# Graph convolution after a bitonic sort: six sign passes replaced by two-way compares, and the cell columns prepared six batches later

## The chip, the cores and the metric

The kernel runs on one core of a Trainium2 chip. The metric is the device time of one launch in microseconds (us). TensorE is called PE here, VectorE DVE, ScalarE ACT, GpSimd POOL and SyncE SP, as the profile calls them. POOL's indirect DMAs gather one row of a table in DRAM per partition.

## The reference, cut to what matters

```python
def gcn_conv(x, W, b, src, dst, n):
    h = x @ W
    deg = jnp.zeros((n,), h.dtype).at[dst].add(1.0) + 1.0
    dinv = jax.lax.rsqrt(deg)
    norm = dinv[src] * dinv[dst]
    agg = jax.ops.segment_sum(h[src] * norm[:, None], dst, num_segments=n)
    return agg + h * (dinv * dinv)[:, None] + b
...
h = gcn_conv(emb, W1, b1, src, dst, NTOKEN)      # 18750 nodes, 64 -> 128
nodes = gcn_conv(h, W2, b2, src, dst, NTOKEN)    # 300000 edges, 128 -> 64
return nodes[input.reshape(-1)].reshape(b_, l_, NINP)
```

The edges are random, so both layers gather rows by source and sum them by destination.

## The kernel before

**Sort.** The edges are packed into keys of 32 bits, 2560 per partition, which lie in the two halves `k_a` and `k_b` of the tile `keys`. A bitonic sort orders them. The list `steps`, built once, holds the steps; DVE walks through it. An "exchange" step reads one half and writes the other with two instructions, a minimum (L1284) and a maximum (L1285), each over 1280 pairs per partition. Each step waits until the step before it is complete. Within a merge round `k` a bitonic sort needs half of its blocks to go up and half to go down. The kernel gets that by a "sign" step (L1293): all 2560 keys are multiplied by +1 or -1 from the table `sgn_t`, so that every exchange may put the minimum low. Rounds 1 to 7 lie within a row, and each begins with such a sign step, seven in all. From round 8 on, PE transposes the keys between exchanges (L937) and the signs are applied while the transposed keys come back from PSUM. Meanwhile PE and ACT prepare the node table in 19 groups (`weigh`); the first six groups stand ahead of the first transpose in PE's order.

**Layers.** After the sort, each of the two layers runs through 466 batches of four "cells" (pairs of a window of sources and a window of destinations). For a batch, DVE builds one-hot tiles of the destinations (L1557, four instructions) and, every second batch, one-hots of the sources (L1462, `s_build`); PE gathers by matmul (L989) and scatters by matmul (L1054). DVE may build batch j once PE is through with batch j-2. Edges of the last 33 node blocks don't fit in cells. They are taken as "items", 128 edges each: POOL fetches their source rows into a ring of 18 slots, `zring` (L684), and PE adds them with a one-hot (L1541 on DVE, L1020 on PE). There are 700 items over the 466 batches of a layer, 1.5 for each. An item may be fetched into a slot once PE has used the item 18 places before it.

**Preparing cells.** The 1862 cells are listed in 15 columns of 128, numbered `g`. In layer 0 each column is prepared just ahead of its use, in three parts on DVE:

- `begins(g)` (L1360 to L1362) waits for a fetch of sorted rows, `rank_rows(g)` (POOL, L639), and works out where each cell begins;
- `sources(g)` (L1372 to L1377), four batches later, waits for a fetch of the cells, `cell_rows(g)` (POOL, L648), which itself needs `begins(g)`;
- `targets(g)` (L1383, L1384), two batches after that, takes what PE transposed.

`prep_at(g)` sets the batch of `begins(g)`: 2 + 4(g-1), so batch 2 for the second column, 6 for the third, 54 for the last. POOL's order is written out ahead: the dictionary `between` puts each of these two fetches in front of an item. The place is the first item of the batch concerned plus the 18 of the ring. POOL issues everything in that order; a wait holds up all that stands behind it.

**After the columns** follows a chain of 17 list steps on DVE, every fourth batch, and at its end a flag (L1455), all counted in batches from the last column (`PREPARED`, `LIST_AT`). Twelve late slices (`LATE`) are added in later batches, from `LISTED + 4` on, every 25 batches.

Of the kernel before, what the change touches and what calls it, by code (L numbers as in the profile page):

```python
# [5 lines left out]
ALU = mybir.AluOpType  # L6
# [7 lines left out]
P = 128  # L14
# [21 lines left out]
CHUNKS, SB = 5, 16  # L36
COLS = (1 << SB) // P
ALL = CHUNKS * COLS
# [33 lines left out]
RING = 18  # L72
# [9 lines left out]
def gcn_program(nc, r_input, emb, w1, b1, w2, b2, edges, out):  # L82
# [8 lines left out]
    with ctx:  # L91
# [37 lines left out]
        k_a, k_b = keys[:, 0:ALL], keys[:, ALL:2 * ALL]  # L129
# [7 lines left out]
        sgn_t = sb("sgn_t", [P, 7, P], BF16)  # L137
        sgn_l = sb("sgn_l", [P, SB - 7, COLS], BF16)
# [29 lines left out]
        base = sb("base", [P, GT + 1], F32)  # L168
# [71 lines left out]
        iotas = sem("iotas")  # L240
# [15 lines left out]
        k_stage = sem("k_stage")  # L256
# [92 lines left out]

        steps = [("sign", 0, k_b, k_a, 0, ALL, 0)]
        turns = []
        done, cur, other = 1, k_a, k_b
        CUT = 3 * COLS

        def cut_last():
# [3 lines left out]
            return done + (0 if cut else 2)  # L361

        for k in range(1, SB + 1):
            if 1 < k < 8:
                steps.append(("sign", k - 1, cur, other, done, ALL, 0))
                done, cur, other = done + 1, other, cur
            for bit in range(k - 1, -1, -1):
                fresh = k >= 8 and bit in (k - 1, 6)
                if fresh:
                    done = cut_last()  # L370
                    turns.append((done, cur, CHUNKS))
                    cur, other = other, cur
                    steps.append(("from_l" if bit == k - 1 else "from_t", k, None, cur, 0, ALL, CUT))
                steps.append(("exchange", 1 << (bit - 7 if bit >= 7 else bit), cur, other, 0 if fresh else done, ALL,
                              CUT if fresh else 0))
                done, cur, other = done + (4 if fresh else 2), other, cur
        for k in range(SB + 1, SB + 4):
            done = cut_last()
            turns.append((done, cur, CHUNKS if k == SB + 1 else 4))
            cur, other = other, cur  # L380
            steps.append(("units", k, None, cur, 0, FOUR, 0))
            fresh = True
            if k == SB + 3:
                steps.append(("meet", k, cur, other, 0, ALL, 0))
                done, cur, other = done + 2, other, cur
                fresh = False
            for stride in [COLS << n for n in range(min(k - SB, 2) - 1, -1, -1)]:
                steps.append(("exchange", stride, cur, other, 0 if fresh else done, FOUR, 0))
                done, cur, other = done + 2, other, cur
                fresh = False  # L390
            wide = ALL if k == SB + 3 else FOUR
            for stride in [1 << n for n in range(SB - 8, -1, -1)]:
                steps.append(("exchange", stride, cur, other, done, wide, 0))
                done, cur, other = done + 2, other, cur
            done = cut_last()
            turns.append((done, cur, wide // COLS))
            cur, other = other, cur
            steps.append(("from_t", k, None, cur, 0, wide, CUT))
            for n in range(6, -1, -1):
                steps.append(("exchange", 1 << n, cur, other, 0 if n == 6 else done, wide, CUT if n == 6 else 0))  # L400
                done, cur, other = done + (4 if n == 6 else 2), other, cur
# [15 lines left out]
        def close_batch(sl):  # L417
            return (CELLS * (sl + 1) - 1) // BT

        LISTED, LIST_STEP, LATE_STEP = 150, 4, 25  # L420
        LATE = [sl for sl in range(SPE) if close_batch(sl) - 3 < LISTED]

        def planned(layer):
# [28 lines left out]
        FIRST_ITEM = [[sum(len(now) for now in plan[:j]) for j in range(NB + 1)] for plan in PLAN]  # L452
# [29 lines left out]
        TILES = -(-EDGES // P)  # L482

        def prep_at(g):
            return 2 + 4 * (g - 1)

        def prep_steps(j):
            return [(name, g) for g in range(1, GT) for name, after in (("begin", 0), ("rel", 4), ("dst", 6))
# [125 lines left out]
        def _(pool):  # L614
# [3 lines left out]
                      allow_small_or_imprecise_dtypes=True).then_inc(iotas, 1)  # L618
            pool.iota(cell[:, :], pattern=[[P, GT + 1]], base=0, channel_multiplier=1).then_inc(iotas, 1)
            pool.iota(zbase[:, :], pattern=[[P, ZB]], base=ZOFF + ZB0 * P, channel_multiplier=0,  # L620
                      allow_small_or_imprecise_dtypes=True).then_inc(iotas, 1)
            for k in range(SB):
                dst, bits, q = (sgn_t[:, k, :], 7, k) if k < 7 else (sgn_l[:, k - 7, :], SB - 7, k - 7)
                pattern = [[0, 1 << (bits - 2 - q)], [1, 2], [1, 2]] if q < bits - 1 else [[1, 2]]
                if k == 0:
                    pattern[2] = [0, 2]
                if q:
                    pattern = pattern + [[0, 1 << q]]
                pool.iota(dst, pattern=[d for d in pattern if d[1] > 1], base=0, channel_multiplier=0,
                          allow_small_or_imprecise_dtypes=True).then_inc(iotas, 1)  # L630
# [31 lines left out]
            for layer in range(2):  # L662
# [6 lines left out]
                        pool.wait_ge(tab1_out[n], 16 * TAB1[n])  # L669
                between = {}  # L670
                if layer == 0:
                    for g in range(1, GT):
                        for at, what in ((prep_at(g) - 2, rank_rows), (prep_at(g) + 1, cell_rows)):
                            between.setdefault(FIRST_ITEM[0][max(at, 0)] + RING, []).append((what, g))
                listed = layer > 0
                for i, (kind, blk, n) in enumerate(ITEMS[layer]):
                    for what, g in between.get(i, []):
# [438 lines left out]
        def _(dve):  # L1116
# [3 lines left out]
            at = [0]  # L1120
# [58 lines left out]
            low = k_a[:, 0:EC].bitcast(I32)  # L1179
# [55 lines left out]

            link(dve.tensor_scalar(odd_i[:, :], it_y[:, 0:1], 1, None, ALU.bitwise_and))
            link(dve.tensor_copy(odd[:, :], odd_i[:, :]))
            dve.wait_ge(iotas, 5 + SB)
            link(dve.tensor_scalar(sgn_t[:, 6, :], sgn_t[:, 6, :], odd[:, 0:1], None, ALU.add))
            for sgn in (sgn_t, sgn_l):  # L1240
                link(dve.tensor_scalar(sgn[:, :, :], sgn[:, :, :], 1.0, -2.0, ALU.is_equal, ALU.mult))
                link(dve.tensor_scalar(sgn[:, :, :], sgn[:, :, :], 1.0, None, ALU.add))

# [44 lines left out]
            for what, k, src, dst, before, wide, cut in steps:  # L1288
                if before:
                    dve.wait_ge(k_stage, before)  # L1290
                if what == "sign":
                    a, b = (x.rearrange("p (g j) -> p g j", j=P) for x in (src, dst))
                    dve.tensor_tensor(b, a, sgn_t[:, k:k + 1, :].to_broadcast([P, ALL // P, P]), ALU.mult).then_inc(k_stage, 1)  # L1293
                elif what == "exchange":
                    for lo, up in ((0, cut), (cut, wide)) if cut else ((0, wide),):
                        if came:
# [161 lines left out]
            for layer in range(2):  # L1458
# [90 lines left out]
                for j in range(NB):  # L1549
# [4 lines left out]
                    for c in range(j * BT, min((j + 1) * BT, ST)):  # L1554
                        t = c % BT
# [51 lines left out]
                with dve.If(many >= 1):  # L1607
# [47 lines left out]
                    with dve.Fori(0, ALL) as t:  # L1655
# [13 lines left out]
                        s = dve.value_load(xspan[0:1, 0:1], min_val=0, max_val=PADB - 1)  # L1669
# [45 lines left out]
```

## Time and profile before

| | us |
|---|---|
| median of three runs | 3635.78 (3633.93 to 3636.93) |
| the profiled execution, its own time | 3641.68 |
| its span, first to last instruction | 3639.8 |
| edges, degrees, keys (up to the first sort step) | 0 to 389.7 |
| sort | 389.7 to 1040 |
| cell and item lists, ahead of the layers | 1040 to 1070 |
| layers 0 and 1, then the output | 1070 to 3640 |

The stages come from the timeline of DVE. The times of single instructions are of the profiled execution, which took 5.9 us longer than the median, 1.9 us of it outside the span.

### The profile page before, as it was taken

To read this page: it belongs to the slowest core of one execution; us is meant where nothing else is said; L and a number is where in the kernel's file an instruction comes from. 1 tells how busy PE (TensorE), PEld (TensorE's weight loads), DVE (VectorE), ACT (ScalarE), POOL (GpSimd) and SP (SyncE) were. 2 spreads that over 40 slices of the span, in tenths; PEclk is the share of its full clock that TensorE was granted. 3 is DMA by queue.
4 is the path that set the end of the run, shared out by engine and by line. 5 is a ranking of instruction groups with operands and counts; after the bars stand their busy time and mean duration, and the time that the engine had idled before them with its cause. 6 is when DMAs were issued, how large, how long until landed. Compare 5 with 4: busy or idle time off the path is not lost.

```text
span 3639.8 us, 74778 instructions
## 1 busy us (share of the span) xinstructions
PE 2650.7 (73%) x27730; PEld 2445.0 (67%) x27730; DVE 3015.5 (83%) x8656; ACT 1342.3 (37%) x3124; POOL 1933.9 (53%) x1717
## 2 busy tenths in 40 slices
PE   5999444442127888999999996999999999991000
PEld 4887222321126788999999996999999999991000
DVE  9999999999968899999999995899898889992000
ACT  4776211221134334444444442444444444440000
POOL 2000000000027666777787773777777777786776
PEclk9999565665559999999999998999999999996555
DMA  3000000000013333434444445344334344447310
GB/s 85 0 0 0 18 13 13 18 13 9 0 41 88 86 90 85 97 98 102 98 99 102 97 100 140 94 99 98 99 99 99 98 96 102 100 98 289 54 27 12
DMA packets 202648, 269.00 MB, mean 74 GB/s; under 512 B 99119, under 2 KB 111704, under 8 KB 202039
## 3 DMA queue, kind: packets, MB, share of 16 engines
q1 hardware_dynamic: 147912, 185.41, 17.0%
q0 software_dynamic: 54416, 79.31, 12.1%
q8 instruction: 203, 3.33, 0.4%
q14 instruction: 117, 0.96, 0.1%
HBM read 213.38 MB, written 52.14 MB: 73 GB/s over the span
## 4 chain that ended last, share of the span: by engine, by line
PE 46%; DVE 36%; POOL 10%; issue 5%; DMA 2%; SPq 1%; ACT 1%; POOLq 0%; DVEq 0%
PE ps L1054 16%; PE ps L989 16%; PE ps L871 9%; DVE keys L1284 7%; DVE oh L1557 7%; DVE keys L1285 7%; DVE keys L1462 4%; POOL out L739 3%; POOL arena L730 3%; POOL zring L684 3%; DVE zoh L1541 2%; PE ps L1020 2%; PE ps L1025 1%; PE ps L937 1%; DVE arena L1468 1%
## 5 line engine op out<-in xcount | busy, mean ns | idle before, releaser
L989 PE MATMUL ps<-arena,keys 128*128 128x192 bf16 x11184 | 1932.9, 247 | 49.4 <-DVE oh L1557 20.4
L1054 PE MATMUL ps<-steps_oh,oh 128*128 128x192 bf16 x11172 | 1927.5, 247 | 0.0
L684 POOL DMA_INDIRECT zring<-table,sidx x1400 | 1626.5, 1162 | 561.1 <-issue 355.2
L830 ACT ACTIVATE steps_oh<-ps 128x384 bf16<-128x384 f32 x1864 | 913.5, 490 | 1268.8 <-PE ps L989 1265.8
L989 PEld LDWEIGHTS ps<-arena,keys 128*128 128x128 bf16 x11184 | 1099.8, 98 | 58.7 <-DVE oh L1557 27.8
L1054 PEld LDWEIGHTS ps<-steps_oh,oh 128*128 128x128 bf16 x11172 | 1097.5, 98 | 6.1 <-issue 0.3
L1557 DVE TENSOR_SCALAR oh<-io_h,dl 128x384 bf16<-128x384 int16 x3724 | 968.5, 321 | 27.9 <-PE ps L1054 27.1
L1462 DVE TENSOR_SCALAR keys<-keys,lanes 128x1024 bf16<-128x1024 int16 x1398 | 598.3, 482 | 20.1 <-DMA keys<-srel 14.1
L639 POOL DMA_INDIRECT arena<-line,row_i x16 | 15.6, 973 | 1030.5 <-DVEq L1348 1025.9
L937 PE MATMUL ps<-ident,keys 128*128 128x128 f32 x464 | 101.2, 412 | 313.3 <-DVE keys L1285 308.8
L1541 DVE TENSOR_SCALAR zoh<-io_h,dl 128x128 bf16<-128x128 int16 x1172 | 261.9, 264 | 77.5 <-PE ps L1054 74.4
L937 PEld LDWEIGHTS ps<-ident,keys 128*128 128x128 f32 x464 | 93.0, 222 | 329.6 <-DVE keys L1285 324.7
L1284 DVE TENSOR_TENSOR keys<-keys 128x1280 f32<-128x1280 f32 (+4 forms) x233 | 278.9, 1197 | 17.4 <-ACT keys L801 9.6
L1020 PE MATMUL ps<-zring,zoh 128*128 128x192 bf16 x1172 | 214.5, 249 | 89.5 <-DVE oh L1557 83.7
L1285 DVE TENSOR_TENSOR keys<-keys 128x1280 f32<-128x1280 f32 (+4 forms) x233 | 277.6, 1191 | 0.0
L758 ACT ACTIVATE steps_oh<-colf,arena 128x128 bf16<-128x128 f32 x784 | 240.4, 389 | 78.9 <-PE ps L871 78.8
L1135 DVE TENSOR_TENSOR oh<-iorep,arena 128x1024 bf16<-128x1024 bf16 (+1 forms) x392 | 262.7, 755 | 0.4 <-DVE arena L1185 0.4
L871 PE MATMUL ps<-oh 128*128 128x147 bf16 x1568 | 231.1, 314 | 0.3 <-DVE oh L1135 0.3
L871 PEld LDWEIGHTS ps<-oh 128*128 128x128 bf16 x1568 | 173.2, 118 | 40.9 <-DVE oh L1135 17.7
L1020 PEld LDWEIGHTS ps<-zring,zoh 128*128 128x128 bf16 x1172 | 101.8, 98 | 127.1 <-DVE oh L1557 119.5
L801 ACT ACTIVATE keys<-ps 128x512 f32<-128x512 f32 x70 | 41.5, 597 | 311.0 <-PE ps L937 310.8
L730 POOL DMA_INDIRECT arena<-nodes,oidx x130 | 122.7, 943 | 56.4 <-issue 56.4
(249 smaller groups left out, 1659.8 us busy)
## 6 DMA issues: line engine op xcount, KB each, us to landing
keys<-srel SPq DMA_DIRECT2D x466, 256.0 KB
out<-zring SPq DMA_DIRECT2D x1, 25600.0 KB, 72.9
zring<-table,sidx POOLq DMA_INDIRECT x1400
table<-arena SPq DMA_DIRECT2D x19, 384.0 KB, 2.8
table<-sgn_l SPq DMA_DIRECT2D x38, 144.0 KB
nodes<-arena SPq DMA_DIRECT2D x38, 96.0 KB
arena<-in_L_rec_edge_index SPq DMA_DIRECT2D x2, 1171.5 KB, 6.5
arena<-nodes,oidx POOLq DMA_INDIRECT x130
```

The lines of the kernel that those rows point to most:

```text
L684: pool.indirect_dma_start(out=zring[:, i % RING, :], out_offset=None, in_=rows_of, in_offset=bass.IndirectOffsetOnAxis(ap=sidx[:, col:col ...
L830: act.activation(grow[:, j % 2, h * 2 * ROW:(h + 1) * 2 * ROW], pg[h][:, 0:2 * ROW], ACT.Copy).then_inc(evac, 1)
L871: mm = pe.matmul(bank[:, 0:BLOCKS], lane[:, t // TT, :, t % TT] if steps is None else stp[:, t, :], blk[:, t // TT, :, t % TT], start=Fals ...
L989: mm = pe.matmul(pg[t // 2][:, t % 2 * ROW:(t % 2 + 1) * ROW], s_oh[:, j // 2 % 2, k, e:e + P], xtab[:, (w * WIN + k) * ROW:(w * WIN + k + ...
L1020: pe.matmul(pz[:, 0:ROW], zoh[:, u, :], zring[:, u, :], start=False, stop=(n == (ZT if blk < ZB - 1 else ZLAST) - 1)).then_inc(zmm, 1)
L1054: mm = pe.matmul(sums(sl, k), dwin[:, j % 2, t, k * P:(k + 1) * P], grow[:, j % 2, t * ROW:(t + 1) * ROW], start=False, stop=(w == CELLS - ...
L1135: dve.tensor_tensor(o.rearrange("p (s j t) -> p s j t", s=HH // TT, t=TT), iorep[:, 0:m, :].unsqueeze(1).to_broadcast([P, HH // TT, m, TT] ...
L1284: dve.tensor_tensor(b[:, :, 0, :], a[:, :, 0, :], a[:, :, 1, :], ALU.min).then_inc(k_stage, 1)
L1285: dve.tensor_tensor(b[:, :, 1, :], a[:, :, 0, :], a[:, :, 1, :], ALU.max).then_inc(k_stage, 1)
L1462: made = dve.tensor_scalar(s_oh[:, p % 2, k, :], srow[:, p % 2, :], lanes[:, k:k + 1], None, ALU.is_equal)
L1541: dve.tensor_scalar(zoh[:, place[item], :], io_h[:, 0:P], dl[:, col:col + 1], None, ALU.is_equal)
L1557: made = dve.tensor_scalar(dwin[:, j % 2, t, :], io_h[:, off:off + SUP * P], dl[:, c:c + 1], None, ALU.is_equal)
```

## The change

There are three edits. First, rounds 1 to 6 of the sort lose their sign steps; their exchanges become "two ways" steps of four instructions, which write minimum and maximum the one way round in one half of the blocks and the other way round in the other half. The sign step of round 7 stays. Six of the seven rows of `sgn_t` are neither made (POOL) nor converted (DVE). Second, `prep_at(g)` becomes 8 + 4(g-1): each column but the first is prepared six batches later, and with it the list steps, the flag and, by `LISTED`, the late slices. Third, the two fetches for a column stand at another place among POOL's items.

```diff
-        steps = [("sign", 0, k_b, k_a, 0, ALL, 0)]
+        steps = []
...
-        done, cur, other = 1, k_a, k_b
+        done, cur, other = 0, k_b, k_a
...
-            if 1 < k < 8:
+            if k == 7:
                 steps.append(("sign", k - 1, cur, other, done, ALL, 0))
                 done, cur, other = done + 1, other, cur
             for bit in range(k - 1, -1, -1):
+                if k < 7:
+
+                    steps.append(("two ways", (1 << bit, 1 << (k - 1 - bit)), cur, other, done, ALL, 0))
+                    done, cur, other = done + 4, other, cur
+                    continue
...
-        LISTED, LIST_STEP, LATE_STEP = 150, 4, 25
+        LISTED, LIST_STEP, LATE_STEP = 156, 4, 25
...
-            return 2 + 4 * (g - 1)
+            return 8 + 4 * (g - 1)
...
                         for at, what in ((prep_at(g) - 2, rank_rows), (prep_at(g) + 1, cell_rows)):
-                            between.setdefault(FIRST_ITEM[0][max(at, 0)] + RING, []).append((what, g))
+                            between.setdefault(min(FIRST_ITEM[0][at] + RING, at * 17 // 10), []).append((what, g))
...
-            for sgn in (sgn_t, sgn_l):
+            for sgn in (sgn_t[:, 6:7, :], sgn_l):
...
+                elif what == "two ways":
+                    stride, n = k
+                    a, b = (x.rearrange("p (g d m t s) -> p g d m t s", d=2, m=n, t=2, s=stride) for x in (src, dst))
+                    for d in range(2):
+                        low, high = a[:, :, d, :, 0, :], a[:, :, d, :, 1, :]
+                        dve.tensor_tensor(b[:, :, d, :, d, :], low, high, ALU.min).then_inc(k_stage, 1)
+                        dve.tensor_tensor(b[:, :, d, :, 1 - d, :], low, high, ALU.max).then_inc(k_stage, 1)
```

DVE's order at the start of the sort, round 1 and the first rows of round 2. Before (L1293 is a sign step, L1284 and L1285 an exchange):

```order
L1253 TENSOR_SCALAR onesf<-ident 128x128
L1293 TENSOR_TENSOR keys<-keys,sgn_t 128x2560
L1284 TENSOR_TENSOR keys<-keys 128x1280
L1285 TENSOR_TENSOR keys<-keys 128x1280
L1293 TENSOR_TENSOR keys<-keys,sgn_t 128x2560
L1284 TENSOR_TENSOR keys<-keys 128x640x2
```

The first round and the first row of the second in the changed kernel (L1307 is a minimum, L1308 a maximum):

```order
L1261 TENSOR_SCALAR onesf<-ident 128x128
L1307 TENSOR_TENSOR keys<-keys 128x640
L1308 TENSOR_TENSOR keys<-keys 128x640
L1307 TENSOR_TENSOR keys<-keys 128x640
L1308 TENSOR_TENSOR keys<-keys 128x640
L1307 TENSOR_TENSOR keys<-keys 128x320x2
```

The sign rows are gone, and each exchange has become four rows of half the size.

POOL's order at the start of layer 0, before (L684 fetches items, L639 is `rank_rows` and L648 `cell_rows`, here of columns 1, 2 and the first of 3):

```order
L684 DMA zring<-table,sidx 128x192 x18
L639 DMA arena<-line,row_i 128x128
L684 DMA zring<-table,sidx 128x192 x4
L648 DMA arena<-line,begin 128x192
L684 DMA zring<-table,sidx 128x192 x2
L639 DMA arena<-line,row_i 128x128
L684 DMA zring<-table,sidx 128x192 x4
L648 DMA arena<-line,begin 128x192
L684 DMA zring<-table,sidx 128x192 x2
L639 DMA arena<-line,row_i 128x128
```

The same place in the changed kernel, where the three lines are L692, L646 and L655:

```order
L692 DMA zring<-table,sidx 128x192 x10
L646 DMA arena<-line,row_i 128x128
L692 DMA zring<-table,sidx 128x192 x5
L655 DMA arena<-line,begin 128x192
L692 DMA zring<-table,sidx 128x192 x2
L646 DMA arena<-line,row_i 128x128
L692 DMA zring<-table,sidx 128x192 x5
L655 DMA arena<-line,begin 128x192
L692 DMA zring<-table,sidx 128x192
L646 DMA arena<-line,row_i 128x128
```

The first rank fetch stands behind 10 items where it stood behind 18, and the first cell fetch behind 15 where it stood behind 22. Further on the pattern of 8 rows for a column (6 items, 2 fetches) becomes one of 8 or 9 (6 or 7 items, 2 fetches). Ahead of the last rank fetch, `rank_rows(14)`, there are 98 items and 26 fetches in the changed order, and 96 and 26 in the order before.

DVE's order at the start of layer 0 before: batches 0, 1 and 2, then `begins(1)` (L1360, L1362):

```order
L1462 TENSOR_SCALAR keys<-keys,lanes 128x1024 x3
L1541 TENSOR_SCALAR zoh<-io_h,dl 128x128
L1557 TENSOR_SCALAR oh<-io_h,dl 128x384 x4
L1462 TENSOR_SCALAR keys<-keys,lanes 128x1024 x3
L1541 TENSOR_SCALAR zoh<-io_h,dl 128x128 x2
L1557 TENSOR_SCALAR oh<-io_h,dl 128x384 x4
L1541 TENSOR_SCALAR zoh<-io_h,dl 128x128
L1557 TENSOR_SCALAR oh<-io_h,dl 128x384 x4
L1360 TENSOR_SCALAR k_e,inside<-arena,lowest 128x128
L1362 TENSOR_SCALAR begin<-row_f,inside 128x1
```

The changed kernel, from batch 7 on, where L1477, L1556 and L1572 are the one-hots and L1375, L1377 `begins(1)`:

```order
L1477 TENSOR_SCALAR keys<-keys,lanes 128x1024 x3
L1556 TENSOR_SCALAR zoh<-io_h,dl 128x128 x2
L1572 TENSOR_SCALAR oh<-io_h,dl 128x384 x4
L1556 TENSOR_SCALAR zoh<-io_h,dl 128x128
L1572 TENSOR_SCALAR oh<-io_h,dl 128x384 x4
L1375 TENSOR_SCALAR k_e,inside<-arena,lowest 128x128
L1377 TENSOR_SCALAR begin<-row_f,inside 128x1
```

`begins(1)` stood behind the one-hots of batch 2 and now stands behind those of batch 8; batches 3 to 7 have no preparation between them.

## Rows read from the trace of the kernel before

**Rows 1.** Page, DVE's busy tenths in 40 slices of the span.

```profile
DVE  9999999999968899999999995899898889992000
```

**Rows 2.** Page, the chain that ended last, shares of the span by line.

```profile
PE ps L1054 16%; PE ps L989 16%; PE ps L871 9%; DVE keys L1284 7%; DVE oh L1557 7%; DVE keys L1285 7%; DVE keys L1462 4%; POOL out L739 3%; POOL arena L730 3%; POOL zring L684 3%; DVE zoh L1541 2%; PE ps L1020 2%; PE ps L1025 1%; PE ps L937 1%; DVE arena L1468 1%
```

**Rows 3.** DVE's timeline, start of the sort: start us, us, operation.

```profile
389.72 2.82 DVE L1293 TENSOR_TENSOR keys<-keys,sgn_t 128x2560 f32<-128x2560 f32 x1 [0.15 <-DVE onesf L1253]
392.58 1.49 DVE L1284 TENSOR_TENSOR keys<-keys 128x1280 f32<-128x1280 f32 x1
393.99 1.49 DVE L1285 TENSOR_TENSOR keys<-keys 128x1280 f32<-128x1280 f32 x1
395.51 2.83 DVE L1293 TENSOR_TENSOR keys<-keys,sgn_t 128x2560 f32<-128x2560 f32 x1
```

**Rows 4.** DVE's timeline, a divided exchange of round 7.

```profile
489.71 0.95 DVE L1285 TENSOR_TENSOR keys<-keys 128x768 f32<-128x768 f32 x1
490.58 0.69 DVE L1284 TENSOR_TENSOR keys<-keys 128x512 f32<-128x512 f32 x1
491.18 0.69 DVE L1285 TENSOR_TENSOR keys<-keys 128x512 f32<-128x512 f32 x1
```

**Rows 5.** Groups by form, 380 to 494 us: busy us, mean ns.

```profile
L1284 DVE TENSOR_TENSOR keys<-keys 128x1280 f32<-128x1280 f32 x27 | 40.3, 1492 | 0.9
L1293 DVE TENSOR_TENSOR keys<-keys,sgn_t 128x2560 f32<-128x2560 f32 x7 | 19.8, 2825 | 0.4 <-DVE onesf L1253 0.2
...
L1241 DVE TENSOR_SCALAR sgn_t<-sgn_t 128x896 bf16<-128x896 bf16 x1 | 0.4, 394 | 0.0
```

**Rows 6.** Waits of PE, 390 to 500 us: us, times, longest.

```profile
PE ps L937 <- DVE keys L1285: 22.6, 1, 22.6
```

**Rows 7.** DVE's timeline, batch 2 of layer 0.

```profile
1077.48 1.00 DVE L1557 TENSOR_SCALAR oh<-io_h,dl 128x384 bf16<-128x384 int16 x4
1095.41 0.35 DVE L1360 TENSOR_SCALAR_CACHE_REDUCE k_e<-arena,lowest 128x128 f32<-128x128 f32 x1 [16.93 <-DMA arena<-line,row_i]
```

**Rows 8.** POOL's timeline: items 0 and 2, rank fetches of columns 1 and 14.

```profile
1070.11 0.98 POOL L684 DMA_INDIRECT zring<-table,sidx  x1 [13.34 <-issue]
...
1072.82 0.97 POOL L684 DMA_INDIRECT zring<-table,sidx  x1 [0.30 <-issue]
...
1092.87 0.95 POOL L639 DMA_INDIRECT arena<-line,row_i  x1 [0.30 <-issue]
...
1245.01 0.94 POOL L639 DMA_INDIRECT arena<-line,row_i  x1 [0.30 <-issue]
```

**Rows 9.** Groups of POOL, 1070 to 1092.8 us, then 1092.8 to 1245 us.

```profile
L684 POOL DMA_INDIRECT zring<-table,sidx x18 | 17.3, 960 | 18.5 <-issue 18.5
...
L684 POOL DMA_INDIRECT zring<-table,sidx x78 | 82.5, 1058 | 34.1 <-issue 19.2 <-PE ps L1020 14.9
L648 POOL DMA_INDIRECT arena<-line,begin x13 | 15.1, 1158 | 4.0 <-issue 4.0
L639 POOL DMA_INDIRECT arena<-line,row_i x13 | 12.5, 965 | 4.0 <-issue 4.0
```

**Rows 10.** Waits of POOL, 1092.8 to 1245 us.

```profile
POOL zring L684 <- PE ps L1020: 14.9, 15, 3.5
```

**Rows 11.** Waits of DVE, 1093 to 1250 us.

```profile
DVE k_e L1360 <- DMA arena<-line,row_i: 23.9, 7, 16.9
```

**Rows 12.** PE's timeline, items 2 and 3 in batches 1 and 2.

```profile
1077.61 0.26 PE L1020 MATMUL ps<-zring,zoh 128*128 128x192 bf16 x1 [0.26 <-DMA zring<-table,sidx]
1079.68 0.25 PE L1020 MATMUL ps<-zring,zoh 128*128 128x192 bf16 x1
```

**Rows 13.** DVE's timeline: `begins(14)` in batch 54; source one-hots after batches 140 and 146.

```profile
1248.89 0.34 DVE L1360 TENSOR_SCALAR_CACHE_REDUCE k_e<-arena,lowest 128x128 f32<-128x128 f32 x1 [0.86 <-DMA arena<-line,row_i]
...
1467.90 1.27 DVE L1462 TENSOR_SCALAR keys<-keys,lanes 128x1024 bf16<-128x1024 int16 x3
...
1481.32 1.28 DVE L1462 TENSOR_SCALAR keys<-keys,lanes 128x1024 bf16<-128x1024 int16 x3
```

More of the change, by code:

```diff
@@ L621, in _ @@
                       allow_small_or_imprecise_dtypes=True).then_inc(iotas, 1)
-            for k in range(SB):
-                dst, bits, q = (sgn_t[:, k, :], 7, k) if k < 7 else (sgn_l[:, k - 7, :], SB - 7, k - 7)
+            pool.iota(sgn_t[:, 6, :], pattern=[[0, P]], base=0, channel_multiplier=0,
+                      allow_small_or_imprecise_dtypes=True).then_inc(iotas, 1)
+            for k in range(7, SB):
+                dst, bits, q = sgn_l[:, k - 7, :], SB - 7, k - 7
                 pattern = [[0, 1 << (bits - 2 - q)], [1, 2], [1, 2]] if q < bits - 1 else [[1, 2]]
@@ L1237, in _ @@
             link(dve.tensor_copy(odd[:, :], odd_i[:, :]))
-            dve.wait_ge(iotas, 5 + SB)
+            dve.wait_ge(iotas, 5 + SB - 6)
             link(dve.tensor_scalar(sgn_t[:, 6, :], sgn_t[:, 6, :], odd[:, 0:1], None, ALU.add))
-            for sgn in (sgn_t, sgn_l):
+            for sgn in (sgn_t[:, 6:7, :], sgn_l):
                 link(dve.tensor_scalar(sgn[:, :, :], sgn[:, :, :], 1.0, -2.0, ALU.is_equal, ALU.mult))
```

## Prediction, made before the changed kernel was run

> **What bounds the kernel now.** I read the busy tenths first. DVE is at nine tenths nearly everywhere, except for a dip around 1040 to 1100 us, between the sort and the layers [rows 1]. The chain of waits then says whose work sets the end: PE's two matmul lines of the layers take 32% of the span, the sort's exchanges (L1284, L1285) 14% [rows 2]. The exchanges run one behind the other on DVE, so in the sort DVE's time is the kernel's time. In the dip the timeline of DVE shows one long gap: after the one-hots of batch 2, from about 1078.5 us, DVE waits 16.93 us for a rank fetch [rows 7]. POOL's timeline says why. That fetch went out at 1092.87, behind 18 items that started at 1070.11, though the first few would have done for batches 0 to 2 [rows 8].
>
> **The sort.** A sign step costs 392.58 - 389.72 = 2.86 us of DVE [rows 3]. Six go: -17.2. An exchange over 1280 pairs takes 1.41 us to the next instruction and 395.51 - 393.99 = 1.52 where a step ends, 2.93 together [rows 3]; the 0.11 is the wait between steps. No row has 640 pairs. The nearest have 768 (490.58 - 489.71 = 0.87) and 512 (491.18 - 490.58 = 0.60) [rows 4]; halfway is 0.74. A two-ways step is then 4 x 0.74 + 0.11 = 3.07, which is 0.14 more than before. There are 1 + 2 + ... + 6 = 21 such steps: +2.9. The conversion of `sgn_t` shrinks from seven rows to one: 0.39 us for each of two instructions [rows 5], of which about 0.15 each goes: -0.3. Sum of the sort: **-14.6**. POOL's six fewer rows of `sgn_t` are made hundreds of us before they are used: nothing.
>
> The new views step through memory in another way. In rounds 2 to 6 a pair of neighbouring words, or two words out of four, is read at a time, as in the old exchanges of stride 2 and 1; all 27 full exchanges, those of stride 1 among them, have a mean of 1492 ns and the first, of stride 1, has 1.49 us [rows 3, 5]. Round 1 alone takes every fourth word. No row has that. Below it costs nothing, as the step of two words cost nothing; above I allow each of the 4 x 640 elements a second cycle, at the 1.05 us for 1000 that rows 4 give (0.27 us for 256): 2.7 us. I take nothing, since the nearest row is free, and keep 2.7 for the range.
>
> The Trainium skill has a rule against such steps: Vector Engine (DVE) Microarchitecture Reference, section 5.2, says that a port runs at full rate only on runs of two or more adjacent 4-byte words, and that hopping every element costs about 0.65 cycle. By that rule the old exchanges of stride 1 would be slower than those of stride 2; they aren't [rows 5], so here the trace does not agree for a hop of two words. By an estimate from the page's 0.65 cycle it would cost 10.4 us over the 24 instructions of the six stride-1 steps. A rival below prices the same mechanism from rows.
>
> The work that hides beside the sort stays hidden: PE waits 22.6 us for DVE in front of the first transposes, after the six `weigh` groups [rows 6]; with 14.6 us less it still waits 8. Without that cover each us of those groups would show.
>
> **Layer 0.** I give its times on the clock of the old trace. Preparation no longer stands in batches 2 to 7. PE's period is 1079.68 - 1077.61 = 2.07 us there [rows 12], 2.1 with both items of an odd batch, so batch 6 ends near 1079.7 + 5 x 2.1 = 1090.2, DVE's one-hots of batch 8 take 1.2, and `begins(1)` runs from 1091.4 to 1092.1. The rank fetch, now behind ten items, has been there since 1085: the 16.93 us are gone.
>
> What is late next? POOL. It does nothing but issue, one DMA at a time. From `rank_rows(1)` to `rank_rows(14)` there are 78 + 13 + 13 = 104 issues [rows 9] in 152.1 us [rows 8]; of this 14.9 us in 15 waits lay at PE's ring, less the 0.3 each that every issue shows, so 10.4 us [rows 10]. That leaves 1.363 us an issue. Before `rank_rows(14)` 98 + 26 = 124 issues stand in the new order (122 in the old). The old order served batch 54 with it, the new one serves batch 60.
>
> The 18 first issues took only 960 ns each, the later 78 of the same line 1058 [rows 9]; DVE stood still during most of the first. I take 1.363 for all 124, since DVE no longer stands still. The Trainium skill (SBUF — State Buffer, "Who interferes with whom") has a rule for it: VectorE in its two-port modes and GpSimd shut each other out of a shared pair of ports. By that rule the first issues would lengthen too, as I assume; at their old mean of 1.26 the sum below would be 12 us better.
>
> So: 1070.1 + 124 x 1.363 = 1239.1. One new wait: `cell_rows(1)` is reached after 16 issues, at 1090.3 to 1091.9, and needs `begins(1)`, done at 1092.1; +1.2. Behind it on POOL stand items 15, 16 and on, which PE wants from batch 10. Item 15 goes out at 1093.5; item 2 took 1077.61 - 1072.82 = 4.8 us from issue to use [rows 8, 12], so it comes at 1098.3, where PE would want it at 1096.5. PE loses some 2 us in batches 10 and 11, once. POOL doesn't feel that, and the next cell fetches don't wait: POOL needs 8.8 issues or 12.0 us for a column, DVE 1248.89 - 1095.41 less the six later rank waits of 23.9 - 16.9 = 7.0 us, so 146.5 us for 13 columns, 11.3 each [rows 7, 11, 13]. So `rank_rows(14)` goes out at 1240.3, its data come 1095.41 - 1092.87 = 2.54 later [rows 7, 8], and `begins(14)` starts at 1242.9 in batch 60; it started at 1248.89 in batch 54 [rows 13]: -6.0.
>
> From there the new kernel does what the old one did, six batches on: the same sources and targets, list steps, flag. The old one has then six plain batches to go which the new one has had at the start: 1481.32 - 1467.90 = 13.4 us for six batches behind the flag [rows 13]. Sum of layer 0: **-19.4**. The late slices move by the same six batches, still well ahead of batch 466; the first wait for the flag keeps its distance; the second layer and the output are untouched. None of these costs anything.
>
> **The number.** -14.6 - 19.4 = -34.0 on the execution's own 3641.7 gives 3607.7. That execution is 5.9 us above the median, so against the median of 3635.8 it is **3602 us**. A measurement of this kernel can tell about 0.2%, 7 us, from no change.
>
> **Bounds.** Layer 0: at 152.1/104 = 1.463 us an issue (all ring waits turned into something else) `begins(14)` comes at 1255.1, and the gain is 7.2. With POOL never late, DVE's 13 x 11.3 from 1091.4 sets it: 1238, gain 24. The sort: 11.9 to 14.6. Together -19 to -39, so 3597 to 3617; two or three us on each side for the scatter of a launch: **3594 to 3619**.
>
> **The rivals.**
>
> - *DVE, not POOL, sets the pace of the columns.* For it: the two are within 0.7 us a column, and POOL's slots were short whenever DVE stood. Against: DVE will stand less. Then -38.6: 3597. Chance 0.17.
> - *POOL's issues lengthen*, to 1.46 us or near it, since the batches come faster and no idle stretch is left. Then rank waits of DVE come back in the later columns. -22: 3614. Chance 0.2.
> - *All six stride-1 steps of the new sort hop at a price*: a second cycle for each of 24 x 640 elements, 16.1 us at 1.05 us for 1000 [rows 4], so -18: 3618. Against: the old exchanges of stride 1 pay nothing [rows 3, 5]. Chance 0.05.
> - *The gain doesn't show*: the sort's part is lost in PE's transposes and the wait merely moves from batch 2 to batch 8. For it: the wait for `begins(1)` stays in POOL's order. Against: nothing on PE in the sort is short of time [rows 6], and 13 us of POOL's issues no longer stand before batch 8's fetch. Within 7 us of before; chance 0.03.
> - *Slower: every cell fetch starves PE.* Each of the 14 cell fetches holds back the items behind it until DVE is through with `begins`. If PE then waited a whole 4.8 us in every column, that would be 14 x 4.8 = 67 us, against 34 gained: 3669. It decides from 34/14 = 2.4 us a column. For it: at `begins(1)` only two items are ahead. Against: the place of the fetches moves ahead of PE by 0.8 items a column (6.8 against 6.0). Chance 0.04.
>
> My own case has 0.51. Faster by over 0.2%: 0.93; the same: 0.03; slower: 0.04.
>
> **What will show it.** Right, if: no L1293 but one; quarter instructions at 0.74 us apart, also in round 1; PE's wait before the first transpose near 8 us; no gap of DVE at batch 2; POOL with hardly a wait for PE's ring until column 14, and its rank fetch of column 14 some 170 us after its first item; short waits of PE for an item around batches 10 and 11; some waits of DVE for rank fetches in later columns. Wrong, if the quarter instructions are longer than 0.9 us, if POOL waits at cell fetches beyond the first, or if the stretch between `begins(14)` and the flag is longer than before.

## The result, and the profile after

The changed kernel takes 3603.73 us (median of 7 runs, 3600.25 to 3610.99), the kernel before 3636.36 (8 runs, 3633.93 to 3641.09): a ratio of 0.9911, 95% interval 0.9899 to 0.9922. The prediction was 3602, its range 3594 to 3619. The profiled execution of the changed kernel has a span of 3602.6 us against 3639.8. The sum came out near the mark, but one step of it failed, and the term of the sort was too good by 2.0 of the 2.7 us that were kept for its range.

DVE's busy tenths on the page (40 slices of the span), which answer to [rows 1], and the first shares of the chain that ended last, which answer to [rows 2]:

```profile
DVE  9999999999978899999999995999998989991000
...
PE ps L1062 17%; PE ps L997 17%; PE ps L879 9%; DVE oh L1572 7%; DVE keys L1292 7%; DVE keys L1293 6%; DVE keys L1477 4%; POOL out L747 3%; POOL arena L738 3%; DVE zoh L1556 2%; PE ps L1028 2%; PE ps L945 1%; PE ps L1033 1%; DVE arena L1483 1%; POOL zring L692 1%
```

The picture is the same: PE's matmuls of the layers, and DVE in the sort. What moved has to be read stage by stage.

**Start-up.** The first surprise lies hundreds of us ahead of the sort. The timeline of the kernel before (start us, duration us, engine and operation; L629 are POOL's iotas, a row "x9" spans nine instructions, and PE's row is the first transpose):

```profile
3.24 4.25 POOL L629 IOTA sgn_t<- 128x128 bf16 x7
3.31 19.26 DVE L1144 TENSOR_SCALAR arena<-io_r 128x9 int32<-128x9 int32 x1 [1.74 <-POOL zbase L620]
7.46 16.68 POOL L629 IOTA sgn_l<- 128x512 bf16 x9
26.59 0.37 PE L860 MATMUL ps<-ident,w1s 64*128 64x64 f32 x1 [26.59 <-DVEq L1165]
```

The same stretch of the changed kernel:

```profile
3.24 0.24 POOL L627 IOTA sgn_t<- 128x128 bf16 x1
3.31 0.20 DVE L1152 TENSOR_SCALAR arena<-io_r 128x9 int32<-128x9 int32 x1 [1.74 <-POOL zbase L625]
3.44 17.09 POOL L636 IOTA sgn_l<- 128x512 bf16 x9
5.39 0.17 DVE L1162 MEMSET b1r<- 128x128 f32 x1
5.47 13.90 DVE L1163 CAST io_h<-io_r 128x512 int16<-128x512 int32 x1
21.89 0.36 PE L868 MATMUL ps<-ident,w1s 64*128 64x64 f32 x1 [21.89 <-DVEq L1173]
```

An operation on nine columns takes 19.26 us in the one and 0.20 in the other. In the one it starts beside the first sign iota and ends at 22.57, when the iotas are nearly through (the last ends at 7.46 + 16.68 = 24.1). In the other it is through, the memsets run on beside the iotas, and DVE is held only from the CAST at 5.47 on, to 19.37, again shortly before the end of the last iota (20.5). So an operation of DVE stood held while POOL made its iotas, and the changed kernel has six fewer: PE's first transpose comes 26.59 - 21.89 = 4.7 us earlier, and all behind it. Of this the held operation ends 22.57 - 19.37 = 3.2 us earlier; the other 1.5 come mostly from the memsets, which stand behind it in the one kernel and run ahead of it in the other.

The single iotas in the trace show that DVE does get in between two of them, but late. The held TENSOR_SCALAR ends 0.03 us behind the thirteenth of the sixteen iotas, the CAST 0.29 us behind the seventh of the nine. The TENSOR_SCALAR of the changed kernel, which started beside one iota of 0.24 us, ends 0.03 us behind that one.

**The sort.** DVE's timeline at its start, which answers to [rows 3]:

```profile
384.61 1.34 DVE L1307 TENSOR_TENSOR keys<-keys 128x640 f32<-128x640 f32 x1 [0.15 <-DVE onesf L1261]
385.86 1.34 DVE L1308 TENSOR_TENSOR keys<-keys 128x640 f32<-128x640 f32 x1
387.09 1.32 DVE L1307 TENSOR_TENSOR keys<-keys 128x640 f32<-128x640 f32 x1
388.32 1.29 DVE L1308 TENSOR_TENSOR keys<-keys 128x640 f32<-128x640 f32 x1
389.64 0.83 DVE L1307 TENSOR_TENSOR keys<-keys 128x640 f32<-128x640 f32 x1
390.39 0.82 DVE L1308 TENSOR_TENSOR keys<-keys 128x640 f32<-128x640 f32 x1
...
392.71 0.83 DVE L1307 TENSOR_TENSOR keys<-keys 128x640 f32<-128x640 f32 x1
```

Round 1 takes 389.64 - 384.61 = 5.03 us, its instructions stand 1.24 apart; the first step of round 2 takes 392.71 - 389.64 = 3.07, with starts 0.74 apart, and so do the others. The sign step of round 7 starts at 450.98 instead of 468.40. Rounds 1 to 6 have so become (468.40 - 389.72) - (450.98 - 384.61) = 12.3 us shorter.

PE's wait in front of the first transposes, which answers to [rows 6] (total us, times, longest):

```profile
PE ps L945 <- DVE keys L1293: 12.8, 1, 12.8
```

**Layer 0.** POOL's timeline of the changed kernel: the first item, the rank fetches (L646) of columns 1 and 14, and the cell fetches (L655) of columns 1 and 3. They answer to [rows 8]; the bracket is the wait ahead of the row.

```profile
1052.72 0.98 POOL L692 DMA_INDIRECT zring<-table,sidx  x1 [13.66 <-issue]
1066.02 1.73 POOL L646 DMA_INDIRECT arena<-line,row_i  x1 [0.30 <-issue]
1074.98 0.97 POOL L655 DMA_INDIRECT arena<-line,begin  x1 [0.30 <-issue]
1099.79 0.94 POOL L655 DMA_INDIRECT arena<-line,begin  x1 [1.16 <-DVEq L1378]
1221.83 0.95 POOL L646 DMA_INDIRECT arena<-line,row_i  x1 [0.30 <-issue]
...
2187.80 0.94 POOL L692 DMA_INDIRECT zring<-table,sidx  x1 [22.60 <-DMA table<-sgn_l]
```

DVE's timeline, `begins` of columns 1 and 14, which answer to [rows 7] and [rows 13]:

```profile
1073.79 0.33 DVE L1375 TENSOR_SCALAR_CACHE_REDUCE k_e<-arena,lowest 128x128 f32<-128x128 f32 x1
...
1224.40 0.35 DVE L1375 TENSOR_SCALAR_CACHE_REDUCE k_e<-arena,lowest 128x128 f32<-128x128 f32 x1 [1.00 <-DMA arena<-line,row_i]
```

The waits for rank fetches in layer 0 up to there, which answer to [rows 11] with [rows 7] (total us, times, longest):

```profile
DVE k_e L1375 <- DMA arena<-line,row_i: 5.0, 6, 2.5
```

And PE's for an item:

```profile
PE ps L1028 <- DMA zring<-table,sidx: 2.7, 1, 2.7
```

The gap of 16.93 us is gone, and the rank waits together fell from 23.9 to 5.0. From the first item to `begins(14)` 171.7 us pass instead of 178.8. The last row of POOL above is the first item of the second layer. It stood here in the kernel before:

```profile
2223.77 0.94 POOL L684 DMA_INDIRECT zring<-table,sidx  x1 [26.34 <-DMA table<-sgn_l]
```

From first item to first item, which I call the length of layer 0, that is 1153.7 us before [rows 8] and 2187.80 - 1052.72 = 1135.1 after.

### The profile page after: what moved, and what is told of

Same layout as the page of the kernel before. It is cut to its first block, busy times and chain, and to the rows that moved or that the text cites. A ratio compares the mean times of both kernels' runs of the same rounds, so it can differ in the third digit from the quotient of the medians.

```text
span 3602.6 us, 74810 instructions
## 1 busy us (share of the span) xinstructions
PE 2650.8 (74%) x27730; PEld 2443.5 (68%) x27730; DVE 3003.9 (83%) x8692; ACT 1342.2 (37%) x3124; POOL 1944.1 (54%) x1711
## 4 chain that ended last, share of the span: by engine, by line
PE 48%; DVE 36%; POOL 8%; issue 4%; DMA 2%; SPq 1%; ACT 1%; POOLq 0%; DVEq 0%
PE ps L1062 17%; PE ps L997 17%; PE ps L879 9%; DVE oh L1572 7%; DVE keys L1292 7%; DVE keys L1293 6%; DVE keys L1477 4%; POOL out L747 3%; POOL arena L738 3%; DVE zoh L1556 2%; PE ps L1028 2%; PE ps L945 1%; PE ps L1033 1%; DVE arena L1483 1%; POOL zring L692 1%
## 5 line engine op out<-in xcount | busy, mean ns | idle before, releaser
L692 POOL DMA_INDIRECT zring<-table,sidx x1400 | 1640.3, 1172 | 530.5 <-issue 368.8
L1572 DVE TENSOR_SCALAR oh<-io_h,dl 128x384 bf16<-128x384 int16 x3724 | 971.9, 322 | 27.7 <-PE ps L1062 27.2
L1477 DVE TENSOR_SCALAR keys<-keys,lanes 128x1024 bf16<-128x1024 int16 x1398 | 599.4, 483 | 20.5 <-DMA keys<-srel 14.2
L646 POOL DMA_INDIRECT arena<-line,row_i x16 | 17.3, 1078 | 1016.7 <-DVEq L1363 1012.1
L1556 DVE TENSOR_SCALAR zoh<-io_h,dl 128x128 bf16<-128x128 int16 x1172 | 261.8, 265 | 71.3 <-PE ps L1062 67.5
L1292 DVE TENSOR_TENSOR keys<-keys 128x1280 f32<-128x1280 f32 (+4 forms) x212 | 247.6, 1168 | 17.4 <-ACT keys L809 9.6
L1293 DVE TENSOR_TENSOR keys<-keys 128x1280 f32<-128x1280 f32 (+4 forms) x212 | 246.4, 1162 | 0.0
```

What stands on the lines that cost most here:

```text
L692: pool.indirect_dma_start(out=zring[:, i % RING, :], out_offset=None, in_=rows_of, in_offset=bass.IndirectOffsetOnAxis(ap=sidx[:, col:col ...
L1292: dve.tensor_tensor(b[:, :, 0, :], a[:, :, 0, :], a[:, :, 1, :], ALU.min).then_inc(k_stage, 1)
L1293: dve.tensor_tensor(b[:, :, 1, :], a[:, :, 0, :], a[:, :, 1, :], ALU.max).then_inc(k_stage, 1)
L1477: made = dve.tensor_scalar(s_oh[:, p % 2, k, :], srow[:, p % 2, :], lanes[:, k:k + 1], None, ALU.is_equal)
L1556: dve.tensor_scalar(zoh[:, place[item], :], io_h[:, 0:P], dl[:, col:col + 1], None, ALU.is_equal)
L1572: made = dve.tensor_scalar(dwin[:, j % 2, t, :], io_h[:, off:off + SUP * P], dl[:, c:c + 1], None, ALU.is_equal)
```

## The experiments

My theory after the result is that the gain has three sources. Six iotas less on POOL let DVE start 4.7 us earlier; rounds 1 to 6 are 12.3 us shorter; and in layer 0 POOL's order and the later batch give 18.6 together. The rivals are that the early start is a chance of one launch, that layer 0 gains only because the sort hands over sooner, and that of batch and place one alone does it. Each run was timed beside the kernel before, on the same chip.

### Each half alone

The sort's edit alone leaves `prep_at`, `LISTED` and `between` as they were; the preparation's edit alone leaves the sort and the iotas.

> The kernel before with the sort's edit alone. Theory (POOL's iotas hold DVE back at the start, so that the six rows of sgn_t that are gone are worth 4.7 us there, and the sort itself gives 12.0 with its conversions): the first transposes of PE come at about 21.9 us as in the changed kernel, the first exchange at about 384.6, and the time is 16 to 17 us below before, near 3620. Rival (the early start was a chance of one launch): PE's first transposes at 26.6, the time 12 us below, near 3624. Round 1 at 1.24 us an instruction, rounds 2 to 6 at 0.74, by either.

> The kernel before with the preparation's edits alone: the batch, the place in POOL's order and the due times that follow from them. Theory (the two edits add up): 16 to 17 us below before, near 3620, as layer 0 gave 16.7 between the first item and batch 146; PE's first transposes and the first exchange stay where they were (26.6 and 389.7 us). Rival (my predicted -19.4 was right and the rest was lost in launch scatter): near 3617. Rival (layer 0 gains because the sort hands over earlier): less than 10 us.

The sort alone took 3619.65 us against 3638.26, ratio 0.9949 (0.9935 to 0.9962); PE's first transpose came at 21.89 us and the first exchange at 384.58, as in the changed kernel. The preparation alone took 3620.88, ratio 0.9947 (0.9933 to 0.9960), with the transpose at 26.60. The early start belongs to the sort's edit, and layer 0 gains without the sort's earlier hand-over. The differences are 18.6 and 17.4 us, both above the 16 to 17 that I expected; together they make 36.0, and the changed kernel, run once more below, is 35.6 below before. The halves add up.

### The batch or the place

Each kernel keeps one half of the preparation's edit. The first:

```diff
-                            between.setdefault(min(FIRST_ITEM[0][at] + RING, at * 17 // 10), []).append((what, g))
+                            between.setdefault(FIRST_ITEM[0][max(at, 0)] + RING, []).append((what, g))
```

> The changed kernel with the fetches at their old place in POOL's order (18 items further on), column 1 still prepared from batch 8. Theory (POOL's order counts, as POOL only issues): the rank fetch of column 1 stands behind 27 items, 27 x 1.26 = 34 us and 2.5 more after the first item, where DVE wants it 21 us after it: a stall of 13 to 17 us at batch 8, begins(14) some 12 us later than in the changed kernel, 3614 to 3618. Rival (the later batch alone takes the wait away): no wait over 2 us at batch 8, and the time of the changed kernel, 3604.

It took 3616.33 us (3610.99 to 3619.72), and the stall is back, now at batch 8. DVE's timeline:

```profile
1091.59 0.35 DVE L1375 TENSOR_SCALAR_CACHE_REDUCE k_e<-arena,lowest 128x128 f32<-128x128 f32 x1 [17.00 <-DMA arena<-line,row_i]
```

The group of POOL's issues ahead of that fetch (count, busy us, mean ns, idle before), and its issue:

```profile
L692 POOL DMA_INDIRECT zring<-table,sidx x27 | 27.9, 1033 | 21.6 <-issue 21.0 <-PE ps L1028 0.6
```

```profile
1089.04 0.95 POOL L646 DMA_INDIRECT arena<-line,row_i  x1 [0.30 <-issue]
```

Only 0.6 us of waits for PE's ring lie ahead of the fetch: POOL was issuing all the time. Layer 0 is 1153.2 us long, as before. `begins(14)` starts at 1241.35, 17 us later than in the changed kernel, where I expected 12. The later batch alone gives layer 0 nothing. The median is 3.3 us below that of the sort alone, but the ranges overlap (3618.86 to 3623.67 there).

The second has the new place in the kernel before, with `prep_at(1)` = 2.

> The kernel before with the new place of the fetches alone; column 1 is still prepared from batch 2, so its rank fetch stands ahead of all items and its cell fetch behind five. Theory (POOL's order counts, the batch doesn't): no wait of DVE for a rank fetch at batch 2; R14 behind 115 issues, so some 157 us plus a block of about 4 after POOL's first issue, begins(14) 10 to 15 us earlier than before; the time 10 to 16 below before, 3620 to 3626. Rival (at batch 2 the cell fetch of column 1 holds POOL until PE runs dry: five items ahead, the next not before 1080.6 + 4.8 us): PE waits 6 us or more around batches 3 to 5 and again in later columns, and the gain is under 6 us, above 3630.

It took 3627.74 us, ratio 0.9968 (0.9956 to 0.9980), 10.5 below before, at the low end of the 10 to 16 that I expected. POOL's first fetch of layer 0, then the cell fetch of column 1:

```profile
1070.69 0.98 POOL L639 DMA_INDIRECT arena<-line,row_i  x1 [13.66 <-DVEq L1404]
...
1082.52 1.23 POOL L648 DMA_INDIRECT arena<-line,begin  x1 [4.05 <-DVEq L1363]
```

PE's and POOL's waits up to `begins(14)`, which came at 1237.14:

```profile
PE ps L1020 <- DMA zring<-table,sidx: 7.0, 6, 2.2
```

```profile
POOL arena L648 <- DVEq L1363: 9.8, 3, 4.1
```

DVE doesn't wait at batch 2 any more. But POOL stands 9.8 us in front of three cell fetches, against 1.2 us once in the changed kernel, and PE runs out of items six times, 7.0 us in all, against once for 2.7. Layer 0 takes 1141.8 us: 11.5 less than the 1153.3 of the old order (mean of before and of the sort alone), where both edits give 18.5. So the place is what pays, and the six batches turn its side effect off: they give DVE time to reach `begins(1)` before POOL reaches its cell fetch. The rival's mechanism (PE runs dry) is there too, but smaller than it held: 7.0 us in all, not 6 at the first column alone.

### The iotas

Three kernels move the sign iotas of the changed kernel. The first puts six at the start that nobody reads.

> The changed kernel with the six iotas of sgn_t that are gone put back on POOL at the start; nothing reads their rows. Theory (an iota on POOL and a two-port instruction of DVE shut each other out): PE's first transposes at 26.6 us again instead of 21.9, every later event as much later, the time 4 to 5 us above the changed kernel, near 3608. Rival (POOL's iotas cost nothing, as they are made hundreds of us before their use): 3604, transposes at 21.9.

It took 3607.12 us, and the start is that of the kernel before. Its timeline:

```profile
3.25 4.06 POOL L633 IOTA sgn_t<- 128x128 bf16 x6
3.31 19.27 DVE L1160 TENSOR_SCALAR arena<-io_r 128x9 int32<-128x9 int32 x1 [1.74 <-POOL zbase L625]
26.60 0.36 PE L876 MATMUL ps<-ident,w1s 64*128 64x64 f32 x1 [26.60 <-DVEq L1181]
```

The first exchange comes at 389.29, 4.7 us later than in the changed kernel. So the 4.7 us are the six iotas'. The second goes the other way:

```diff
+            pool.wait_ge(hist_oh, 1)
             pool.iota(sgn_t[:, 6, :], pattern=[[0, P]], base=0, channel_multiplier=0,
```

> The changed kernel with all ten sign iotas behind DVE's first one-hots of the histogram. Theory (DVE is shut out while they run): the transposes come at about 6 us instead of 21.9, the histogram starts 16 us earlier. What the one-hots, bf16 TENSOR_TENSORs, then do decides: if they are shut out like the CAST and the TENSOR_SCALAR of the start, about 17 us come back there, and the time is 3604 to 3607; if they run on as the MEMSETs did, 3588. Rival (the 13.90 us of the CAST had another cause, such as a load): the first CAST stays at 13.9 us, and the time is 3604.

It took 3591.99 us, ratio 0.9874 (0.9859 to 0.9889). Its timeline shows the CAST, PE's transpose, and one-hots of the histogram (L1144) beside the iotas:

```profile
5.47 0.36 DVE L1164 CAST io_h<-io_r 128x512 int16<-128x512 int32 x1
13.08 0.33 PE L869 MATMUL ps<-ident,w1s 64*128 64x64 f32 x1 [13.08 <-DMA b2r<-in_L_rec_b]
24.50 16.69 POOL L637 IOTA sgn_l<- 128x512 bf16 x9
26.11 0.76 DVE L1144 TENSOR_TENSOR arena<-iorep,arena 128x1176 bf16<-128x1176 bf16 x1
29.36 0.76 DVE L1144 TENSOR_TENSOR arena<-iorep,arena 128x1176 bf16<-128x1176 bf16 x1
```

The CAST takes 0.36 us, and the one-hots shown still start 3.25 us apart while nine iotas run, as they do without them. But the start gains only 8.8 us of the 16 I expected: PE then waits for the load of `b2r`. The third kernel puts the iotas beside the exchanges.

> The changed kernel with all ten sign iotas behind the first step of the sort, and their conversion on DVE ahead of the sign step of round 7. Theory (only two-port instructions are shut out; the exchanges are float32 TENSOR_TENSORs at one element a cycle): start-up 16 us shorter, no exchange longer than in the changed kernel, 3587 to 3590. Rival (any TENSOR_TENSOR is shut out while the iotas run): exchanges of rounds 1 to 3 stall for about 17 us, 3604. Rival (start-up has another bound, such as the loads of the weights or edges): start-up gains less than 16 us, down to nothing.

It took 3595.13 us, ratio 0.9879 (0.9863 to 0.9894). POOL makes the iotas from 377.35 on, and DVE's timeline beside them reads:

```profile
377.31 0.83 DVE L1307 TENSOR_TENSOR keys<-keys 128x640 f32<-128x640 f32 x1
378.06 0.82 DVE L1308 TENSOR_TENSOR keys<-keys 128x640 f32<-128x640 f32 x1
```

No exchange is longer. Layer 0 starts at 1043.60 us, with the iotas in the histogram at 1043.63; the two placements are one. I expected 3587 to 3590; the start's second bound, the load, is what is missing. So CAST and TENSOR_SCALAR were held by the iotas, MEMSET and TENSOR_TENSOR were not. The Trainium skill has the rule (SBUF — State Buffer, "Who interferes with whom"): copies, casts and `tensor_scalar` can enter modes that use the pair of ports shared with GpSimd, the first to issue keeps the pair, and `tensor_tensor` has no such mode: it contends only with GpSimd's reads. The trace agrees for the CAST, the TENSOR_SCALAR and the TENSOR_TENSORs beside iotas, which only write; no run here has a copy beside them. That page of the Trainium skill says that the lock lasts for the whole instruction; here one DVE instruction was held for 13.90 us, over seven of nine POOL instructions that take 17.09 us in all.

### Reads or writes

This kernel is the changed one, but round 1 takes its pairs from the four quarters of a lane; it still writes every fourth word. A sort may pair unsorted keys as it likes.

```diff
+                        if before == 0:
+                            c = src.rearrange("p (d t g) -> p d t g", d=2, t=2)
+                            low, high = (c[:, d, t, :].unsqueeze(2).unsqueeze(3) for t in range(2))
```

> The changed kernel, but round 1 of the sort takes its pairs from the four quarters of each lane, so that it reads runs of 640 words and only writes every fourth word; the sort is the same from there on. Theory (reads that hop four words cost the extra 0.5 us of an instruction): round 1's four instructions at 0.74 us, 2.0 us less. Rival (the writes cost it): 1.24 as before. Rival (each side costs about half): near 1.0. In the total at most 2 us, 3602 to 3604, which is at the edge of what can be told; the rows decide.

It took 3601.47 us (3600.15 to 3604.80), which can't be told from the changed kernel; the rows decide. DVE's timeline:

```profile
384.57 1.31 DVE L1310 TENSOR_TENSOR keys<-keys 128x640 f32<-128x640 f32 x1 [0.15 <-DVE onesf L1261]
385.73 1.31 DVE L1311 TENSOR_TENSOR keys<-keys 128x640 f32<-128x640 f32 x1
386.87 1.32 DVE L1310 TENSOR_TENSOR keys<-keys 128x640 f32<-128x640 f32 x1
388.02 1.31 DVE L1311 TENSOR_TENSOR keys<-keys 128x640 f32<-128x640 f32 x1
389.37 0.82 DVE L1310 TENSOR_TENSOR keys<-keys 128x640 f32<-128x640 f32 x1
```

The starts are 1.15 apart instead of 1.24. My theory, that the reads cost it, falls: with runs on both sources the writes still cost 1.15 - 0.74 = 0.41 us, or 0.64 ns an element, and reads and writes together 0.50. Hopping reads alone were not run. The Trainium skill (Vector Engine (DVE) Microarchitecture Reference, 5.2) has 1.71 ns a column instead of 1.054 for a destination that hops 4 KiB at every element, 0.66 more, but 2.50 for a step of 24 words, and says that the penalties of reads and writes only partly add. For writes at a step of four words the trace is at the first, 0.64 ns more, and far from the second. Reads and writes together cost 0.78 ns more, but without the reads alone no run here shows how the two add.

### Together, and the next bound

The first run joins the two that were below the changed kernel, the second also issues the small loads ahead of the edges, the third is the changed kernel again.

> The two changes that paid, together: the changed kernel with all ten sign iotas behind the first one-hots of the histogram, and round 1 of the sort fed from the four quarters of each lane. Theory (they lie at two places of one chain and add up): transposes at 13.1 us, behind the load of b2r; the first exchange at 375.7; round 1's instructions 1.15 apart; 9 us below the changed kernel, 3591 to 3594. Rival (the 0.3 us of round 1 aside, the start's 8.9 us are partly given back later): less than 6 us below the changed kernel.

> The kernel of the run before this one, with the four small loads of weights and biases issued ahead of the two loads of the edge list. Theory (with the iotas gone, the start waits for b2r, which lies behind 2.3 MB of edges): PE's first transposes at 7.5 to 8.5 us instead of 13.1; DVE's first instruction on the edges at 11 to 14 us, as they land, instead of 16.0; 2 to 5 us less. Rival (the edges come so much later that nothing is won): that instruction at 16 us or later, the same time.

> The changed kernel once more, beside the two others of this call and the kernel before. Theory: 32 to 36 us below before, and layer 0, from POOL's first item to its first item of the second layer, 1134 to 1137 us, against 1153 to 1154 with the old preparation. Rival (that stretch scatters by as much as the edit moves it): outside 1132 to 1139.

They took 3594.47, 3593.84 and 3603.07 us against 3638.70 for the kernel before; ratios 0.9877 (0.9861 to 0.9894), 0.9872 (0.9855 to 0.9888) and 0.9898 (0.9882 to 0.9915). The first two are 9 us below the changed kernel, 0.25%; which of the four kernels with late iotas is best can't be told. With the loads ahead, DVE waits for the next load:

```profile
7.57 0.37 PE L869 MATMUL ps<-ident,w1s 64*128 64x64 f32 x1 [7.57 <-DVEq L1174]
14.93 1.39 DVE L1189 TENSOR_SCALAR keys<-arena 128x2352 int32<-128x2352 int32 x1 [4.44 <-DMA arena<-in_L_rec_edge_index]
```

The transposes are 5.4 us earlier, the edges' first instruction only 1 us (14.93 against 16.00 in the kernel that only moves the iotas), which was half of the least I expected, and the time is the same. The start is now bound by the edge list itself.

Over all profiles layer 0 is 1153.7 and 1152.9 us long with the old preparation, and 1133.6 to 1136.9 in the nine with batch and place both new, in the mean 1134.8. The stretch doesn't scatter by what the edit moves.

## Why the prediction was right or wrong, step by step

- **POOL's iotas: wrong.** The failed step is "POOL's six fewer rows of `sgn_t` are made hundreds of us before they are used: nothing". I asked when their result is needed, not what runs beside them while they are made. They were worth 4.7 us, on the path, as putting six back shows. The two operations of 19 us lay in the trace of before.
- **Six signs and 21 steps: right but for round 1.** The quarter instructions are 0.74 us apart and a step 3.07, as worked out, in rounds 2 to 6. Round 1 cost 5.03 instead of 3.07; "I take nothing" should have been 2.0 of the 2.7 kept for the range. Rounds 1 to 6 gave 12.3 where 17.2 - 2.9 = 14.3 stood. The hop of four words has a price; the hop of two has none here, as rounds 2 to 6 show again.
- **Conversions:** the first exchange comes 389.72 - 384.61 = 5.1 us earlier, 4.7 of it the start; 0.4 is left, 0.3 was predicted.
- **PE's cover held:** it still waits 12.8 us before its first transposes; I expected 8. Of the 22.6 [rows 6] the sort took 12.3, not 14.6, and PE's own work was through 2.5 us sooner after the start of the sort (75.9 us against 78.4); why stays open.
- **Layer 0: mechanism right, size nearly.** 18.5 us by the means of the experiments, 19.4 predicted. POOL's mean issue is (1221.83 - 1066.02)/114 = 1.367 us, 1.363 predicted, and the first ten are already 1.33 apart; the last rank fetch goes out 169.1 us after the first item (170 predicted); `begins(14)` comes 7.1 us earlier instead of 6.0. One detail was misplaced: the cell fetch of column 1 isn't held, since `begins(1)` had started 1.2 us ahead of it; a wait of 1.16 us came at column 3. PE ran out of an item once, for 2.7 us, some 3 us later than the prediction had it; the hold from which I had worked that out did not happen, so the near hit is luck.
- **From `begins(14)` to the flag (L1455):** 220.1 us instead of 217.2. Over all profiles it is 219.5 to 222.0 in the nine with both edits, 219.9 with the sort's edit alone and 217.2 before. Two profiles of the old preparation don't tell scatter from a lengthening of some 2 us, and a cause isn't shown. Behind the flag the six plain batches came out as priced: up to the first item of the second layer it takes 743.6 us in the mean of the nine and 757.1 in the mean of those two, 13.5 less where 13.4 stood. So layer 0's 18.5 are 7.1 - 2.1 + 13.5.
- **The signs of being wrong.** All three that I had set were seen: round 1's quarter instructions are longer than 0.9 us, POOL waited at a cell fetch beyond the first, and the stretch up to the flag was longer. Each was small: 2.0, 1.2 and some 2 us.
- **The sum.** 4.7 more than foreseen at the start, 2.0 less in the sort and 0.9 less in layer 0 partly cancel. The number was good to 2 us by luck as much as by its mechanism: without the unforeseen 4.7 the same terms give some 31 us where 34.0 stood.

Between the two profiled spans the terms make 4.7 + 0.4 + 12.3 + 18.6 = 36.0 of the 37.2 us. Of the rest, 1.2 lies in the second layer, from its first item to the first fetch for the output, which no edit touches and which is 1070.3 to 1075.7 us long over all profiles. Why DVE gets in between POOL's iotas so late wasn't tried and stays open.

## What to carry to other kernels

Work that is "off the path" on GpSimd may hold VectorE by running beside it: look for tiny VectorE operations with absurd durations at the start of a trace, and put such iotas beside operations that aren't held. When a DMA comes late, count what stands ahead of it in its issuer's order before moving its consumer: here the later batch alone gave layer 0 nothing, the earlier place alone 11.5 us, and both together 18.5. A halved loop isn't always half the time: its new step through memory has to be looked at on the write side too.

## What the hardware showed that I had not expected

- While POOL made nine iotas, a 512-column CAST of DVE took 13.90 us, and while it made sixteen, a nine-column TENSOR_SCALAR took 19.26; in the kernels that make the sign iotas later they take 0.36 and 0.17. MEMSETs, bf16 one-hots and float32 minima ran beside them at their usual length.
- A float32 TENSOR_TENSOR over 640 elements lets the next start after 0.74 us when it reads and writes runs or steps by two words, after 1.15 when only its writes step by four, and after 1.24 when reads and writes do.
